# Two tiles of gathered rows per superstep fetched row by row on SyncE and ScalarE

## The edit

Two tiles a superstep are fetched row by row: the last tile of group 9 and the last tile of group 10. SP fetches all 128 rows of the first and the first 64 of the second; ACT fetches the other 64 at the top of its superstep, after it has fetched their addresses. POOL gathers 64 tiles a superstep instead of 65. SP begins when PE has finished group 9 of the superstep before (it was group 10), issues the node loads after the first 32 rows, and fetches its addresses for the next superstep before it stores the node tiles; the wait for a store's landing now stands ahead of the load into that slot. The table of addresses has one row more, since the last fetch reads one ahead.

```diff
@@ -59,7 +59,9 @@
     SETTLED_LAST = 1
     APART = 3
     assert SETTLED_LAST == 1 and LAST_G > 3
-    SP_TILE = (SG - 1, GT - 1)
+    ROW_TILES = ((SG - 2, GT - 1), (SG - 1, GT - 1))
+    HALF = P // 2
+    SP_ROWS, ACT_ROWS = P + HALF, HALF
     ROW_B = 4 * D
     LOADS = 32
     assert LAST_G < SG
@@ -81,7 +83,7 @@
     DB = NB * D
 
     h_table = nc.dram_tensor("h_table", [N, D], F32, kind="Internal").ap()
-    row_table = nc.dram_tensor("row_table", [S_LAST, P], I32, kind="Internal").ap()
+    row_table = nc.dram_tensor("row_table", [S_LAST + 1, len(ROW_TILES) * P], I32, kind="Internal").ap()
     agg_table = nc.dram_tensor("agg_table", [AGG_ROWS, DB], F32, kind="Internal").ap()
 
     ctx = ExitStack()
@@ -152,8 +154,9 @@
 
 
         src_now = sb("src_now", [P, ST], I32)
-        row_at = sb("row_at", [S_LAST, P], I32)
-        row_now = sb("row_now", [1, P], I32)
+        row_at = sb("row_at", [S_LAST, len(ROW_TILES), P], I32)
+        row_sp = sb("row_sp", [1, SP_ROWS], I32)
+        row_act = sb("row_act", [1, ACT_ROWS], I32)
         gath = sb("gath", [P, SG, GT, D])
         gath_b = gath[:, :, :, :].bitcast(U8)
         h_bytes = h_table.rearrange("n d -> (n d)").bitcast(U8)
@@ -242,8 +245,10 @@
         s_rsrc = sem("s_rsrc")
         s_rscale = sem("s_rscale")
         s_rtab = sem("s_rtab")
-        s_rnow = sem("s_rnow")
-        s_row = sem("s_row")
+        s_rnow_sp = sem("s_rnow_sp")
+        s_rnow_act = sem("s_rnow_act")
+        s_row_sp = [sem(f"s_row_sp{n}") for n in range(len(ROW_TILES))]
+        s_row_act = sem("s_row_act")
         s_bn_g = sem("s_bn_g")
         s_std_g = sem("s_std_g")
         s_ps = sem("s_ps")
@@ -293,13 +298,12 @@
 
         def pool_tiles(groups, j):
 
-            return tiles_in(groups, j) - (groups == SG and j == SP_TILE[0])
+            return tiles_in(groups, j) - len([1 for jr, _ in ROW_TILES if groups == SG and j == jr])
 
         def gathered(groups, s, j):
 
-            if groups == SG or j == SP_TILE[0]:
-                return s * (16 * pool_tiles(SG, j)) + 16 * GT
-            return s * (16 * pool_tiles(SG, j)) + 16 * (GT - pool_tiles(SG, j) + tiles_in(groups, j))
+            first = 16 * (GT - pool_tiles(SG, j))
+            return s * (16 * pool_tiles(SG, j)) + (first + 16 * pool_tiles(groups, j))
 
         def last_of(q):
 
@@ -355,6 +359,16 @@
                 sp_store_nt(sp, q, k, row + i * P, rows)
             for q, rows in tiles:
                 hold(sp, s_out[q], k * 16 + 16)
+
+        def fetch_rows(eng, kind, listed, i0, tile, p0, semaphore):
+
+            j, t = tile
+            _, at = nc.values_load_multi_w_load_instructions(
+                listed[0:1, i0:i0 + LOADS], engines=[kind], min_val=0, max_val=(N - 1) * ROW_B,
+                skip_runtime_bounds_check_because="the copy that uses it checks its own bounds")
+            for i in range(LOADS):
+                eng.dma_start(gath_b[p0 + i:p0 + i + 1, j, t, :],
+                              h_bytes[bass.ds(at[i], ROW_B)].rearrange("(a e) -> a e", a=1)).then_inc(semaphore, 16)
 
         @block.sync
         def _(sp):
@@ -384,8 +398,9 @@
             load_list(TYP, etype, 0)
             sp.dma_start(comp_sb[:, :, :].rearrange("p r b -> p (r b)"),
                          comp.rearrange("r b -> (r b)").partition_broadcast(P)).then_inc(s_comp, 16)
-            sp.dma_start(row_at[:, :], src[0:S_LAST * ST * P].rearrange("(s t e) -> s t e", t=ST, e=P)[
-                :, SP_TILE[0] * GT + SP_TILE[1], :]).then_inc(s_rsrc, 16)
+            for n, (j, t) in enumerate(ROW_TILES):
+                sp.dma_start(row_at[:, n, :], src[0:S_LAST * ST * P].rearrange("(s t e) -> s t e", t=ST, e=P)[
+                    :, j * GT + t, :]).then_inc(s_rsrc, 16)
             for c in range(3, NCHUNK):
                 load_x(c)
             for to, what in ((basis_sb[:, :, :, :], basis.rearrange("b (h p) o -> p b h o", p=P)),
@@ -396,44 +411,47 @@
                 sp.dma_start(to, what).then_inc(s_par, 16)
 
             sp.wait_ge(s_rscale, 1)
-            sp.dma_start(row_table[:, :], row_at[:, :]).then_inc(s_rtab, 16)
+            sp.dma_start(row_table[0:S_LAST, :], row_at[:, :, :].rearrange("s n e -> s (n e)")).then_inc(s_rtab, 16)
+            sp.dma_start(row_table[S_LAST:S_LAST + 1, :],
+                         row_at[0:1, :, :].rearrange("s n e -> s (n e)")).then_inc(s_rtab, 16)
             sp.wait_ge(s_flag, 1)
             windows = sp.value_load(flag_i[0:1, 0:1], min_val=0, max_val=1)
             for i in range(XS):
                 sp.wait_ge(s_hd[i], 16 * len(range(i, NCHUNK, XS)))
             sp.wait_ge(s_hr, 16)
-            def list_rows(s):
-
-                sp.dma_start(row_now[0:1, :], row_table[bass.ds(s, 1), :]).then_inc(s_rnow, 16)
-
-            def fetch_rows(s):
-
-                hold(sp, s_rnow, s * 16)
-                hold(sp, s_agg, s * SG)
-                j, t = SP_TILE
-                for p0 in range(0, P, LOADS):
-                    _, at = nc.values_load_multi_w_load_instructions(
-                        row_now[0:1, p0:p0 + LOADS], engines=[mybir.EngineType.SP], min_val=0,
-                        max_val=(N - 1) * ROW_B,
-                        skip_runtime_bounds_check_because="the copy that uses it checks its own bounds")
-                    for i in range(LOADS):
-                        p = p0 + i
-                        sp.dma_start(gath_b[p:p + 1, j, t, :],
-                                     h_bytes[bass.ds(at[i], ROW_B)].rearrange("(a e) -> a e", a=1)
-                                     ).then_inc(s_row, 16)
-
             with sp.If(windows):
                 sp_load_nt(sp, REST, NPAIR * STEP, REST_N)
-                sp.wait_ge(s_rtab, 16)
-                with sp.Fori(1, S_LAST) as s:
-                    list_rows(s)
+                sp.wait_ge(s_rtab, 32)
+
+                def list_rows(s):
+
+                    sp.dma_start(row_sp[0:1, :], row_table[bass.ds(s, 1), 0:SP_ROWS]).then_inc(s_rnow_sp, 16)
+
+                def rows_and_pair(s):
+
+                    hold(sp, s_rnow_sp, s * 16)
+                    hold(sp, s_agg, s * SG - 1)
+                    fetch_rows(sp, mybir.EngineType.SP, row_sp, 0, ROW_TILES[0], 0, s_row_sp[0])
                     for q, rows in PAIR:
+                        if not (isinstance(s, int) and s == 1):
+                            hold(sp, s_out[q], s * 16 - 16)
                         sp_load_nt(sp, q, s * STEP - STEP + q * P, rows)
-                    fetch_rows(s)
+                    for p0 in range(LOADS, P, LOADS):
+                        fetch_rows(sp, mybir.EngineType.SP, row_sp, p0, ROW_TILES[0], p0, s_row_sp[0])
+                    hold(sp, s_agg, s * SG)
+                    for p0 in range(0, HALF, LOADS):
+                        fetch_rows(sp, mybir.EngineType.SP, row_sp, P + p0, ROW_TILES[1], p0, s_row_sp[1])
+                    list_rows(s + 1)
                     for q, rows in PAIR:
                         sp_store_nt(sp, q, s - 1, s * STEP - STEP + q * P, rows)
-                    for q, rows in PAIR:
-                        hold(sp, s_out[q], s * 16)
+
+                list_rows(1)
+                rows_and_pair(1)
+                with sp.Fori(2, S_LAST) as s:
+                    rows_and_pair(s)
+                for q, rows in PAIR:
+                    sp.wait_ge(s_out[q], S_LAST * 16 - 16)
+                sp.wait_ge(s_rnow_sp, S_LAST * 16)
 
                 sp_node_tiles(sp, S_LAST - 1, (S_LAST - 1) * STEP, PAIR)
                 sp_store_nt(sp, REST, 0, NPAIR * STEP, REST_N)
@@ -582,8 +600,11 @@
                     pe.wait_ge(s_rows, j + 1)
                 else:
                     hold(pe, s_gath[j], gathered(groups, s, j))
-                    if groups == SG and j == SP_TILE[0]:
-                        hold(pe, s_row, s * (16 * P))
+                    if groups == SG and j == ROW_TILES[0][0]:
+                        hold(pe, s_row_sp[0], s * (16 * P))
+                    if groups == SG and j == ROW_TILES[1][0]:
+                        hold(pe, s_row_sp[1], s * (16 * HALF))
+                        hold(pe, s_row_act, s * (16 * ACT_ROWS))
                 free = g - 1 if j < 2 else g - 2
                 if not (isinstance(s, int) and s == 0 and j < MS):
                     hold(pe, s_flush, free)
@@ -756,6 +777,10 @@
 
             def superstep(s, after):
 
+                act.dma_start(row_act[0:1, :], row_table[bass.ds(s, 1), SP_ROWS:SP_ROWS + ACT_ROWS]).then_inc(s_rnow_act, 16)
+                hold(act, s_rnow_act, s * 16)
+                for p0 in range(0, ACT_ROWS, LOADS):
+                    fetch_rows(act, mybir.EngineType.Activation, row_act, p0, ROW_TILES[1], HALF + p0, s_row_act)
                 for j in range(GT):
                     hold(act, s_gath[j], gathered(SG, s, j))
                 stage(s + 1, 0, min(GT, after))
@@ -795,6 +820,10 @@
             with act.If(windows):
                 first_superstep()
```

(8 more changed lines are left out.)

## What the kernel has to compute

```python
h = relu(layernorm(x))
W = einsum('rb,bio->rio', comp, basis)
h_all = einsum('ni,rio->nro', h, W)
agg = segment_sum(h_all[src, edge_type], dst, num_segments=6250)
z = gelu(agg + h @ loop_w + h_bias + h)
out = x + (z - mean(z)) * rsqrt(var(z) + 1e-5) * ln_gamma + ln_beta
```

## Where the time went without the edit

| | |
|---|---|
| median of 3 runs | 2009.36 us (2009.14 to 2009.51) |
| the profiled execution | 2009.61 us, span 2007.9 us |
| PE busy | 1345.7 us (67%) |
| POOL busy | 1505.7 us (75%) |
| DVE busy | 854.9 us (43%) |
| ACT busy | 348.1 us (17%) |
| granted PE clock, mean | 0.812 |
| DMA moved | 247.79 MB, mean 123 GB/s |
| chain that ended last | POOL 62%, issue 22%, PE 8%, DMA 3%, DVE 2% |

### Its profile

The page is one execution under the profiler, slowest core; times in us unless marked ns, Lnnn a source line. Parts: engine busy times, 40 slices in busy tenths (PEclk is TensorE's granted clock), DMA queues, the critical chain, the costliest instruction groups (busy, mean ns, idle before and its releaser), DMA issues.

```text
span 2007.9 us, 31481 instructions
## 1 busy us (share of the span) xinstructions
PE 1345.7 (67%) x7667; PEld 1233.2 (61%) x7667; DVE 854.9 (43%) x2485; ACT 348.1 (17%) x533; POOL 1505.7 (75%) x1611
## 2 busy tenths in 40 slices
PE   2377767766767677676675766757767667576677
PEld 1376656656666566665665666656656566566566
DVE  6875334344243343443524425334344253442433
ACT  5641111112011021111111201111111011020113
POOL 7777777777777777777777777777777777777775
PEclk9988878878788787787887878878778788787788
DMA  9634344343443443434434434344343443443433
GB/s 340 213 108 123 109 120 122 110 120 111 117 121 109 120 122 108 121 109 120 122 110 120 116 113 121 109 120 122 110 119 109 119 121 110 120 121 109 121 109 93
DMA packets 112699, 247.79 MB, mean 123 GB/s; under 512 B 31326, under 2 KB 59800, under 8 KB 112678
## 3 DMA queue, kind: packets, MB, share of 16 engines
q0 software_dynamic: 76256, 208.29, 36.0%
q1 hardware_dynamic: 35162, 32.87, 5.1%
q10 hardware_dynamic: 1260, 6.40, 0.8%
HBM read 234.62 MB, written 12.81 MB: 123 GB/s over the span
## 4 chain that ended last, share of the span: by engine, by line
POOL 62%; issue 22%; PE 8%; DMA 3%; DVE 2%; POOLq 1%; SPq 1%; ACT 1%; DVEq 0%; ACTq 0%
POOL gath L484 62%; PE p_sum L593 6%; DMA gath<-h_table,src_now 3%; PE p_out L546 1%; SPq L366 1%; DVE bn L870 0%; DVE bn_g L870 0%; POOLq L287 0%; DMA acc<-in_src 0%; PE p_out L539 0%; DVEq L1035 0%; DVE M L937 0%; POOLq L288 0%; PE p_out L537 0%; ACT xc L684 0%
## 5 line engine op out<-in xcount | busy, mean ns | idle before, releaser
L484 POOL DMA_INDIRECT gath<-h_table,src_now x1523 | 1440.0, 946 | 464.2 <-issue 454.7
L593 PE MATMUL p_sum<-M,gath 128*128 128x128 f32 x6448 | 1021.8, 332 | 543.9 <-DMA gath<-h_table,src_now 407.9
L593 PEld LDWEIGHTS p_sum<-M,gath 128*128 128x128 f32 x6448 | 982.8, 243 | 587.4 <-issue 343.1
L1029 DVE TENSOR_TENSOR acc<-acc,p_sum 128x256 f32 x269 | 113.1, 421 | 921.9 <-PE p_sum L593 919.0
L937 DVE TENSOR_TENSOR M<-here,p_wide 128x192 f32<-128x192 f32 x1076 | 309.0, 349 | 9.2
L546 PE MATMUL p_out<-basis_sb,acc 128*128 128x256 f32 (+1 forms) x784 | 205.9, 423 | 0.6 <-DVE acc L1029 0.6
L546 PEld LDWEIGHTS p_out<-basis_sb,acc 128*128 128x128 f32 (+1 forms) x784 | 172.1, 220 | 31.9 <-DVE acc L1029 0.8
L745 ACT CAST src_now<-srcT 128x36 int32 (+3 forms) x47 | 10.3, 219 | 819.7 <-DMA gath<-h_table,src_now 818.9
L926 DVE TENSOR_TENSOR here<-dloc,p_wide 128x192 f32<-128x192 f32 x269 | 93.6, 348 | 91.9 <-issue 91.9
L669 ACT ACTIVATE z_nt<-z_nt 128x256 f32<-128x256 f32 (+1 forms) x49 | 20.4, 417 | 462.8 <-DVE z_nt L836 462.8
L537 PE MATMUL p_out<-bias_sb,ones 1*128 1x256 f32 (+1 forms) x98 | 43.1, 527 | 79.6 <-ACT hT_nt L663 79.6
(11 more groups left out here) (96 smaller groups left out, 413.0 us busy)
## 6 DMA issues: line engine op xcount, KB each, us to landing
gath<-h_table SPq DMA_DIRECT2D x2944, 1.0 KB
gath<-h_table,src_now POOLq DMA_INDIRECT x1523, 2.8
xc<-in_x SPq DMA_DIRECT2D x8, 768.0 KB, 9.9
h_table<-xc ACTq DMA_DIRECT2D x8, 768.0 KB, 7.7
x_nt<-in_x SPq DMA_DIRECT2D x48, 128.0 KB
h_nt<-h_table SPq DMA_DIRECT2D x48, 128.0 KB
out<-y_nt SPq DMA_DIRECT2D x48, 128.0 KB, 2.0
gath<-in_x,src_now POOLq DMA_INDIRECT x66, 4.4
```

The lines of the kernel that those rows point to most:

```text
L484: pool.indirect_dma_start(to, None, table, bass.IndirectOffsetOnAxis(ap=index, axis=0)).then_inc(semaphore, 16)
L593: last = nc.tensor.matmul(p_sum[j % MS][:, half * P:(half + 1) * P], gath[:, j, t, half * P:(half + 1) * P], M[:, j % MS, t, :, :].rearran ...
L1029: nc.vector.tensor_tensor(window, window, p_sum[j % MS][:, 0:KB * WIN].rearrange("p (c w) -> p c w", c=KB), ALU.add).then_inc(s_flush, 1)
```

## A guess before measuring

POOL bounded the kernel before; SyncE's queue would now, at 80.5 us a superstep: 121 + 23 x 80.5 = 1972.5 us for the last rows, plus 43 to a span end near 2016. Predicted 2017 us, range 1981 to 2052.

## On the chip

The edit cost 4.4% of the run time.

The change makes the kernel slower: 2097.86 us median (2094.39 to 2098.26), against 2009.43 us for the kernel before on the same chip, a ratio of 1.0436 with a 95% interval of 1.0418 to 1.0454. The profiled execution has a span of 2092.6 us.

The account below looks back on a forecast made before the run.

Parts of the forecast that it names:

- POOL bounds the kernel before: POOL's gathers: one starts every 1250 ns without a gap, 65 in each of 23 supersteps, about 81.3 us.
- 23 gathers fewer: POOL's queue: one gather less each superstep gives 23 x 1.25 = 28.8 us, ending at 1980.6 us if only that counted.
- SP's queue becomes the pacer: SyncE's queue: 80.5 us a superstep against POOL's 80.0; first rows only some 5 us earlier than 126.33, never catching up.
- The two stores, more waits and the loop's end add about 1.8 us: End of SyncE's superstep: stores, further waits and the loop's end together, about 1.8 us of the 80.5 us estimate.
- 0.6 us for the list: SyncE's address list fetch, issued just before the stores: some 0.6 us of its landing should still be exposed each superstep.
- the six blocks of rows with their gaps: SyncE's row fetches: six blocks of 32 rows at 10.52 us and five address-reading gaps of 2.03 us take 73.3 us.
- the estimate of 80.5 us: SyncE's whole superstep: 78.1 us for rows, list fetch, node loads and way to the first row, plus 1.8 and 0.6.
- ACT's 64 rows fit into its long wait: Top of ScalarE's superstep: its 64 rows, about 28 us by SyncE's rates, fit into its long wait there.
- From PE's last full group to the end about 43 us: Kernel's end, after the last rows land near 1972.5 us: 43 us with all gathers landed, against 49.5 before.
- The other side: SyncE's loop takes 79.5 us or less, POOL stays pacer, kernel ends near 1981 us; faster was given 0.33.

## Afterwards

### Why the prediction was wrong

The main cause: in the changed kernel SP's queue sets the pace with 84.05 us a superstep, where POOL would need 80.0, and the largest part of the excess comes from the jump back at the end of SP's loop. Behind the loop's branch SP's queue now stands still for 3.1 us on average, where in the kernel before the next instruction followed after 0.2 us. With SP's supersteps written out the distance fell to 80.33 us and the kernel's ratio from 1.0436 to 1.0013; with half of the jumps it was 1.0258, and there a superstep over a jump took 83.68 us and one without 81.20. So of the 3.7 us that go with the loop 2.5 are shown to be the jump's; the other 1.2 went with the loop as well, but weren't taken apart. The other part is that SP is loaded to its limit: with 32 of its 192 rows left out the kernel took 1985.6 us, 28.6 below the kernel before.

What the queue does in the stop is fetch instructions: each of the 21 stops has a packet of the instruction queue that starts and ends in it, and between 200 and 1900 us the changed kernel has 121 such packets and the kernel before none. The Trainium skill, Runtime: NRT & Kernel Launch, section Instruction fetch mechanics, says that a taken branch whose target lies outside the engine's current two-page window forces a DMA fetch of the target page before execution goes on. The runs agree: packets of the instruction queue went from 14 to 147, and were 87 without the loop, where the longer code is fetched as well but nothing stops for it. With 128 rows in the loop's body the kernel before showed no stop, with 160 and 192 rows it is there, 2.8 and 3.1 us on average. That the longer body is the reason is an inference from these three lengths and that page; no run changed the length of the code alone.

The prediction was that the time would be 2017 us, with 1981 to 2052 for the range; 2097.9 was measured. Point by point:

- POOL bounds the kernel before, at 1.25 us a gather, and 23 gathers fewer are worth 28.8 us if nothing else limits. Right: with 32 of SP's rows left out, 28.6 us were gained.
- SP's queue becomes the pacer, and being as long as POOL's superstep it never makes up its late start. Right: its first rows went out at 123.14 us, where POOL had begun at 87, and its last at 2045.6, when PE had waited 19.8 us for them. It holds without the jump too: with the supersteps written out 80.33 us a superstep against POOL's 80.0 gained nothing over the kernel before.
- "The two stores, more waits and the loop's end add about 1.8 us", and 0.6 us for the list: **this is the step that failed.** The stores took 0.86 us, but the stop at the loop's end took 3.1 us on average where a fraction was allowed; it makes 21 x 3.1 = 65 us. The kernel before showed no stop at its branch, and it was assumed that the same loop with half as many rows again would show none. The list's landing was sized well: about 0.5 us of it showed in the kernel without the loop, and in the changed kernel it was hidden in the stop. In the same sum the six blocks of rows with their gaps were put at 73.3 us and took about 74.4 (10.80 + 61.55 and one reading of addresses, 2.1), which is 1.1 us more. Together, less the landing that didn't show, the estimate of 80.5 us became 84.05. From superstep 2 to 23 that makes 21 x 3.55 = 75 us, about the whole miss in the span, 2092.6 against 2016.
- ACT's 64 rows fit into its long wait. Right: with them left out SP's superstep moved only from 84.05 to 83.92 us on average, and the time from 4.4 to 4.0 per cent above the kernel before, in one run. The queues of SP and ACT don't slow each other either; 32 rows of SP's take 10.8 us in both.
- From PE's last full group to the end about 43 us. Near: 2092.6 - 2047.2 = 45.4.
- The other side, that the loop takes 79.5 us or less and the kernel gains 28 us, didn't come about. The range reached only 1.5 us of loop beyond the estimate, though the prediction itself said that each us is worth 23; a queue that had to repeat an estimate to within 2 per cent deserved more width above.

Without the loop the superstep came out at 80.33 us against the 80.5 of the forecast, and the ratio of 1.0013 makes 2012 us on the chip of the forecast, 5 below 2017. So near a hit comes partly from small terms that cancel: there the six blocks of rows with their gaps took 74.0 us against 73.3, and everything else 6.3 against 7.2. And that run took the loop's register work out together with its jumps.

### What to carry to other kernels

Work that leaves a busy engine for an idle queue has to be summed over the whole cycle of that queue, with the loop's own end in the sum: at 80.33 us against the 80.0 of the engine that it relieves it has already become the next bound, and each superstep's microsecond counts as often as there are supersteps. When a loop's body grows, look for a stop between its branch and its first instruction, and for packets of the instruction queue; writing out the loop, or two turns in one pass, takes the stops away or halves their number. Here 32 rows fewer on the queue (left out, not moved elsewhere) gave 28.6 us below the kernel before, where writing out the loop only drew level with it.

### What the runs showed of the hardware

- A jump back on SP's queue stopped it for 3.1 us on average with a body of 192 rows (2.7 to 3.7), for 2.8 with 160 rows, and for 0.2 with 128 rows. In a loop of two supersteps the distance over a jump was 2.5 us longer on average than within a pass.
- With 128 rows in the body no packet of the instruction queue was moved between 200 and 1900 us, with 192 rows 121, and one of them lay in each stop. The same code written out moved 67 in that time and SP's queue didn't stop for them.
- Row DMAs with an address from a register go out every 0.32 to 0.34 us, 0.23 of them the DMA instruction itself, and SP's queue kept its rate beside ACT's: 10.8 us for 32 rows on SP with and without ACT's 64.
- Reading 32 addresses into registers takes 2.03 to 2.15 us on SP, so a sixth of the time of SP's row fetches is the reading of their addresses.
